# Finished rows of a transformer tower: ScalarE scales, GpSimd joins the residual, in place of one VectorE operation

### Which function is being tuned?

```python
h = tok(x)                                   # 2048 rows of 512
h = h + attn(layernorm(h))
z = layernorm(h)
logits = z @ gate_w
scale  = top_k(logits, 2).values.sum(-1, keepdims=True)
y = square(relu(z @ up_w)) @ down_w + (z @ expert_weight) * scale
mu, var = mean(y), mean((y - mu) ** 2)       # over the row
out = h + (y - mu) * rsqrt(var + 1e-5) * ln_gamma + ln_beta
```

### What was edited?

In groups 0 to 6 the VectorE operation `finish` (multiply by the row's factor, add `h1b`) goes away. At unit 2 ScalarE multiplies `y` by the factor in place (after its `exps(4, a)`), and GpSimd then adds `h1b` (after its `count_minus_max(7, a)`, ahead of the low halves of unit 3). The last group keeps its own ending.

```diff
@@ gpsimd
+            def finish(j, g):
+                pool.wait_ge(s_lz, g * TILES + j + 1)
+                need(pool, s_out[j], 16 * g)
+                nc.gpsimd.tensor_tensor(fin[:, j], y[:, j], h1b[:, g % 2, j], ALU.add).then_inc(s_fin, 1)
...
                     if i == 2 and spread:
                         count_minus_max(7, a)
+                    if i == 2 and g > 0:
+                        for j in range(TILES):
+                            finish(j, g - 1)
...
                 if j == 0:
-                    pool.wait_ge(s_lz, 1)
+                    pool.wait_ge(s_lz, (GROUPS - 1) * TILES + 1)
@@ scalar
+            def scaled_rows(j, g):
+                act.wait_ge(s_zg, g * TILES + j + 1)
+                act.wait_ge(s_rsy, g + 1)
+                copy(y[:, j], y[:, j], rsy[:, j:j + 1]).then_inc(s_lz, 1)
...
                         inverse_sums(0, a)
                         exps(4, a)
+                    if i == 2 and g > 0:
+                        for j in range(TILES):
+                            scaled_rows(j, g - 1)
@@ vector
-            def finish(j, g):
-                n = g * TILES + j + 1
-                dve.wait_ge(s_zg, n)
-                dve.wait_ge(s_rsy, g + 1)
-                dve.wait_ge(s_h1b, n)
-                need(dve, s_out[j], 16 * g)
-                nc.vector.scalar_tensor_tensor(fin[:, j], y[:, j], rsy[:, j:j + 1], h1b[:, g % 2, j], ALU.mult,
-                                               ALU.add).then_inc(s_fin, 1)
...
-                    if i == 2:
-                        for j in range(TILES):
-                            finish(j, before)
```

### Where does the old version spend its time?

How to read it: one execution, slowest core, us unless ns; L and a number is a source line. 1 busy time by engine, 2 the same in 40 slices (tenths; PEclk the granted TensorE clock), 3 DMA queues, 4 the chain that set the end, 5 groups by cost and what they waited for, 6 DMA issues and landing times.

```text
span 561.9 us, 10509 instructions
## 1 busy us (share of the span) xinstructions
PE 531.1 (95%) x4277; PEld 356.3 (63%) x4277; DVE 335.7 (60%) x600; ACT 263.3 (47%) x432; POOL 226.5 (40%) x210
## 2 busy tenths in 40 slices
PE   6888789999989998999999999999899999999995
PEld 4755576656765676657665676567665766567773
DVE  6898687668863458335853576346933585254214
ACT  2666357853564154623662356415462365233321
POOL 2422140264644545444754454454534474020002
PEclk9988799999999999999999999999999999999999
DMA  8939310201212022201230111202220121000101
GB/s 283 411 133 327 123 41 1 77 1 39 57 59 78 0 76 76 78 1 38 77 110 6 38 57 58 78 2 74 77 77 0 38 76 38 2 1 1 37 1 37
DMA packets 19760, 39.20 MB, mean 70 GB/s; under 512 B 3489, under 2 KB 4097, under 8 KB 19073
## 3 DMA queue, kind: packets, MB, share of 16 engines
q1 hardware_dynamic: 17200, 33.03, 16.8%
q0 software_dynamic: 1792, 4.33, 2.9%
q10 hardware_dynamic: 720, 1.18, 0.6%
HBM read 32.93 MB, written 5.60 MB: 69 GB/s over the span
## 4 chain that ended last, share of the span: by engine, by line
PE 74%; DVE 9%; DMA 5%; issue 5%; ACT 3%; POOL 3%; DVEq 0%; SPq 0%; POOLq 0%; ACTq 0%
PE bank L1476 25%; PE bank L1466 25%; PE bank L1433 7%; PE bank L1514 6%; PE bank L1374 4%; DMA dn_raw<-in_down 3%; DVE fin L1052 2%; DVE up_raw L909 1%; PE bank L1278 1%; POOL stage L432 1%; PE bank L1232 1%; DVE stage L936 1%; PE bank L1240 1%; DMA nwc<-in_norm_w 1%; DVE rz L945 1%
## 5 line engine op out<-in xcount | busy, mean ns | idle before, releaser
L1010 DVE TENSOR_TENSOR sq_hl<-sqr,sq_hl 128x512 f16<-128x512 f32 x64 | 52.0, 813 | 106.4 <-ACT sq_hl L551 106.4
L1476 PE MATMUL bank<-up_raw,sq_hl 128*128 128x512 f16 (+1 forms) x510 | 110.3, 367 | 0.5 <-DVE up_raw L909 0.5
L671 ACT ACTIVATE relu<-bank 128x512 f32<-128x512 f32 x64 | 38.1, 596 | 136.4 <-PE bank L1466 136.4
L439 POOL TENSOR_TENSOR ph<-stage,ph 128x512 f16<-128x512 f32 x48 | 58.5, 1218 | 88.4 <-ACT stage L634 87.7
L1476 PEld LDWEIGHTS bank<-up_raw,sq_hl 128*128 128x128 f16 x510 | 49.2, 98 | 51.7 <-issue 1.7
L1466 PE MATMUL bank<-xt,dn_raw 128*128 128x256 f16 x576 | 70.8, 273 | 0.0
L432 POOL TENSOR_TENSOR stage<-lnc,stage 128x512 f32<-128x512 f32 x48 | 65.1, 1371 | 7.7 <-DMA stage<-tok_max 7.5
L1466 PEld LDWEIGHTS bank<-xt,dn_raw 128*128 128x128 f16 x576 | 55.8, 98 | 8.1 <-issue 1.7
L633 ACT ACTIVATE ph<-stage 128x512 f16<-128x512 f32 x48 | 30.0, 626 | 51.7 <-DVE stage L936 51.1
L425 POOL TENSOR_TENSOR yt_hl<-yn,yt_hl 128x512 f16<-128x512 f32 x15 | 17.3, 1156 | 81.9 <-ACT yt_hl L551 81.9
L1374 PE MATMUL bank<-oht,sc_hl 128*128 128x256 f16 x256 | 41.4, 278 | 7.6 <-DVE stage L936 6.5
(11 more groups left out here) (256 smaller groups left out, 810.8 us busy)
## 6 DMA issues: line engine op xcount, KB each, us to landing
stage<-tok_max SPq DMA_DIRECT2D x48, 256.0 KB, 3.4
up_raw<-in_up SPq DMA_DIRECT2D x4, 1024.0 KB, 14.5
dn_raw<-in_down SPq DMA_DIRECT2D x2, 2048.0 KB, 13.3
out_rows<-fin SPq DMA_DIRECT2D x14, 256.0 KB, 2.0
ex_raw<-in_proj_t ACTq DMA_DIRECT2D x4, 256.0 KB, 4.6
dn_raw<-in_wq SPq DMA_DIRECT2D x1, 1024.0 KB, 8.6
dn_raw<-in_wk SPq DMA_DIRECT2D x1, 1024.0 KB, 10.1
ph<-in_wv SPq DMA_DIRECT2D x1, 1024.0 KB, 12.3
```

The lines of the kernel that those rows point to most:

```text
L439: nc.gpsimd.tensor_tensor(ph[:, 1, pr, :], stage[:, i % STAGES], ph[:, 0, pr, :], ALU.subtract).then_inc(s_pl, 1)
L671: nc.scalar.activation(relu[:, n % 2], psU[n % 2][:, :], ACT.Relu, scale=2.0 ** -(XSHIFT + RSHIFT)).then_inc(s_relu, 1)
L1010: nc.vector.tensor_tensor(sq_hl[:, n % RING, 1], sqr[:, n % 2], sq_hl[:, n % RING, 0], ALU.subtract).then_inc(s_sl, 1)
L1476: last = mm(dst, sq_hl[:, n % RING, h, t], dn_w(2 * i + half_, b)[:, cols], start=i == 0 and half_ == 0 and h == b, stop=i == UNITS - 1 an ...
```

### What were the times without the change?

| what | value |
|---|---|
| time, median of 3 runs | 562.01 us (559.77 to 564.12) |
| profiled execution: time, span | 563.98 us, 561.9 us |
| TensorE matmul busy | 531.1 us (95%) |
| VectorE busy | 335.7 us (60%) |
| ScalarE busy | 263.3 us (47%) |
| GpSimd busy | 226.5 us (40%) |
| chain that ended last, share of TensorE | 74% |

### Faster or slower?

New time over old: 0.9896, so faster.

| what | before | after |
|---|---|---|
| time, median | 561.07 us (4 runs, 559.77 to 564.12) | 555.87 us (4 runs, 554.48 to 556.92) |
| ratio | | 0.9896, 95% interval 0.9863 to 0.9929 |
| profiled execution, span | 561.9 us | 552.9 us |
| VectorE busy | 335.7 us | 324.2 us |
| ScalarE busy | 263.3 us | 271.9 us |

The interval of the ratio, taken on 562 us, is a gain of 4.0 to 7.7 us. First the waits of TensorE after the change, 130 to 545 us (total, times, longest), and one stretch of its busy time; they answer to the earlier trace rows.

What follows compares the result with a forecast made beforehand. TensorE was taken to bound the kernel where the change acts; of its 6.5 us of waits for VectorE's counts 6.0 us were expected to come off: 562.0 - 6.0 = 556.0 us, range 553.8 to 560.0.

Steps and rivals of the forecast that it cites:

- TensorE bounds this part, and its waits for the counts are all it loses: TensorE, 130 to 545 us: its only wait that counts is 6.5 us in all, once in each of six groups.
- Without the pair the counts end about 2.2 us sooner in the longest case: VectorE, unit 3's counts: without the 2.30 us finishing operations the score, 1.58 us late, should no longer wait.
- Of 6.5 us of waits 6.0 us come off, as GpSimd's additions slow the division a little: TensorE's saved waits come off the end: at most 6.5 us, 6.0 us expected.
- The deduction: A little taken off the 6.5 us for GpSimd's additions slowing VectorE's division beside them, leaving 6.0 us.
- The added work lands in idle time: Each group: two ScalarE copies of 0.72 us and two GpSimd additions of 1.26 us fit idle 4.59 and 4.52 us.
- The strongest way to the other side: Unit 5: GpSimd's later low halves or ScalarE's in-order wait cost TensorE about 1.5 us in seven groups, ending near 566 us.

### Why was the prediction right?

The main cause, shown from both sides: VectorE's two finishing operations (the pair) stood ahead of the counts that TensorE's next score product needs, and TensorE, which is busy nearly all the time otherwise, waited there once in each of six groups, 6.5 us in all in the profiled execution. With the pair moved behind those counts but left on VectorE, the kernel took 555.85 us, as with the change (555.87 us); with the change in place and two unused operations of the same form put back at the old spot, it took 562.55 us, as without it (561.41 us beside it). Within the noise of these runs, which engine does the finishing is of no matter for the time; that it stands ahead of the counts on VectorE is what costs.

- **TensorE bounds this part, and its waits for the counts are all it loses.** Right. After the change the waits are gone and its busy time is 50.00 us of 50 in the stretch that had 48.41 us.
- **Without the pair the counts end about 2.2 us sooner in the longest case.** Right, a little under: they were 1.58 us late and are now 0.93 us early against TensorE, 2.5 us in all.
- **Of 6.5 us of waits 6.0 us come off, as GpSimd's additions slow the division a little.** The sum held (the ratio 0.9896 is 5.8 us of 562 us, 4.0 to 7.7 us), but partly by luck, for three things came out otherwise than it reckoned. The deduction did not happen: in all six groups the division's middle step takes its plain 0.69 us after the change. A wait cost TensorE more than the idle time in its row, for a reason that is open: from the first to the last gate product the profiled execution is 7.7 us shorter for 6.5 us of waits, about 0.2 us more for each of six. The other traces bear this out: between these marks the three kernels without such waits take 419.6 to 419.8 us, the one with a single wait of 0.9 us 420.8 us, those with six waits of 2.8 and 5.6 us in all 423.5 and 426.6 us. And the execution from which the 6.5 us were read was a long one, 563.98 us against a median of 561.07 us. The first two would make the gain larger than forecast; that it is not fits the third, if usual runs wait less, which no trace shows.
- **The added work lands in idle time.** Right. ScalarE's wait for the counts in that place fell from 4.59 us to 0.74 us, and with GpSimd's additions done twice the kernel took 555.56 us and TensorE waited no more than with the change.
- **The strongest way to the other side, TensorE waiting about 1.5 us at unit 5 for GpSimd's later low halves.** It did not come; doubling the additions, which pushes them 2.5 us further back, did not bring it either.
- **What the prediction did not see.** It took the 2.30 us of the pair as VectorE's own time. Two such operations take 1.40 us; the rest, in two groups, is one of them held up by a GpSimd low half (in a third group both are held up by GpSimd operations, 3.34 us in all), and in the other three the division's middle step goes from 0.69 to 0.93 us. With GpSimd's low halves alone held off until the division was done, and the pair left in place, the waits fell from 6.5 to 2.8 us and the time by 2.1 us (1.2 to 3.1 us). So over half of the waits, by the trace, was a collision and not work; in the timed runs its share is less sure. The change removed both at once: the pair is gone, and GpSimd's low halves, now behind its additions, begin only after the counts have ended. Moving the pair alone did as much. So the sum did not suffer. For part of the change it would have: with one of the two tiles finished on VectorE, 2.6 us of waits were expected from 0.74 us saved in each group, and 0.9 us were left.

### What carries over to other kernels?

When one engine is full, look for its repeated short wait, find the instruction that ends it, and ask what stands ahead of that instruction on its engine without being needed for it; moving that work behind it on the same engine gave here all that two other engines gave. Before taking a row's duration as the price of an operation, compare it with the same form elsewhere in the trace: 2.30 us for a pair that takes 1.40 us in other groups was here a collision, and it went when GpSimd's operation was held back. And before taking waits from a trace as the price in time, see where the profiled execution lies among the timed runs.

### What did the runs show of the hardware?

A VectorE operation with two full inputs in SBUF (the on-chip memory) that begins while a GpSimd operation on such tiles is under way ended, in nearly all such rows, 0.53 to 0.57 us after GpSimd's. With one tile finished on VectorE and the other by ScalarE and GpSimd, one that began at 159.62 us, beside a GpSimd addition of 159.54 to 160.81 us, ended at 161.36 us (1.74 us, plain 0.69 us). In the kernel before, one that began at 343.28 us, beside a GpSimd operation of 342.20 to 343.66 us, ended at 344.21 us (0.93 us). The step of the division after the one of 1.74 us, which reads one of its inputs from PSUM (the memory that TensorE writes), took its plain 0.69 us from 161.39 us although a GpSimd operation was under way from 160.77 to 162.37 us. The Trainium skill, "SBUF — State Buffer", section "Who interferes with whom", says that VectorE and GpSimd share a pair of ports under an exclusive lock, that a VectorE instruction with two SBUF inputs contends with a GpSimd one that reads SBUF, and that one with at most one SBUF input, outside the modes that use both ports, does not. The trace agrees with both halves, with these numbers.
